# Two-sided feature net in split fp32: tile 1 divided as tile 0, another place for the last pair in seven products, two clips moved

### Which function is being tuned?

```
wh = clip(white_features @ W_ft.T, 0, 1)      # 512x5120 @ 5120x256
bh = clip(black_features @ W_ft.T, 0, 1)
x  = relu(concatenate([wh, bh], axis=1) @ W1.T + b1)   # 512 -> 32
x  = relu(x @ W2.T + b2)                               # 32 -> 32
out = (x @ W3.T + b3) * side_to_move[:, None]          # 32 -> 1
```

### What was edited?

Three things change. Tile 1 arrives and is split like tile 0: first the weights with half of white (512 columns), then the other half of white with black (768 columns), and it is worked on in four pieces instead of three. In the order of pairs, 16 becomes a C pair and 18 an S pair, so there are still eight S pairs; in the last S pair the product P2 (into c11) comes behind P6 instead of before P5. At the end the clips of blocks 0 and 1 each follow right behind their add, and the clip of block 2 stands between the two half adds of block 3.

```diff
--- before.py
+++ after.py
@@ -35,7 +35,7 @@
 
 
 
-PAIRS = "CCCCSCCSDSSDSCDSSSCC"
+PAIRS = "CCCCSCCSDSSDSCDSCSSC"
 SEVENS = [p for p, kind in enumerate(PAIRS) if kind == "S"]
 LAST = KT // 2 - 1
 SUM_BUFS = 2
@@ -54,11 +54,12 @@
 
 SINGLES = slice(P, H + BATCH)
 FINE = 4
-PIECES = [[W_COLS, slice(H, H + BATCH // 2), slice(H + BATCH // 2, H + BATCH), BLACK]] \
-    + [[W_COLS, WHITE, BLACK]] * (FINE - 1) + [[WHOLE]] * (RING - FINE)
-
-ARRIVALS = [[slice(0, H + BATCH // 2), slice(H + BATCH // 2, ROW)], [slice(0, H + BATCH), BLACK]]
-COMES_IN = [[0, 0, 1, 1], [0, 0, 1]]
+EARLY = 2
+PIECES = [[W_COLS, slice(H, H + BATCH // 2), slice(H + BATCH // 2, H + BATCH), BLACK]] * EARLY \
+    + [[W_COLS, WHITE, BLACK]] * (FINE - EARLY) + [[WHOLE]] * (RING - FINE)
+
+ARRIVALS = [[slice(0, H + BATCH // 2), slice(H + BATCH // 2, ROW)]] * EARLY
+COMES_IN = [[0, 0, 1, 1]] * EARLY
 
 PARAMS_AFTER = 2 * RING
 EXTRA = sum(len(p) for p in PIECES) - RING
@@ -121,7 +122,7 @@
     bf16 = mybir.dt.bfloat16
     ALU = mybir.AluOpType
     ACT = mybir.ActivationFunctionType
-    assert KT % RING == 0 and RING % 2 == 0 and SEVENS[0] >= RING // 2 and SEVENS[-1] < LAST - 1
+    assert KT % RING == 0 and RING % 2 == 0 and SEVENS[0] >= RING // 2 and SEVENS[-1] < LAST
 
 
     packed_v = packed.rearrange("(p t) n -> p t n", t=KT)
@@ -414,16 +415,16 @@
 
 
             whole = slice(0, BATCH)
-            add(0, whole, acc[0], 1)
-            add(1, whole, acc[1], 2)
-            clip(0, whole, 1)
-            add(2, whole, acc[2], 3)
-            clip(1, whole, 2)
-            clip(2, whole, 3)
-            for i, (cols, bank) in enumerate(last_halves):
-                add(GROUPS - 1, cols, bank, GROUPS + i)
-            for i, (cols, bank) in enumerate(last_halves):
-                clip(GROUPS - 1, cols, GROUPS + i)
+            for g in range(GROUPS - 2):
+                add(g, whole, acc[g], g + 1)
+                clip(g, whole, g + 1)
+            add(GROUPS - 2, whole, acc[GROUPS - 2], GROUPS - 1)
+            (first, first_bank), (second, second_bank) = last_halves
+            add(GROUPS - 1, first, first_bank, GROUPS)
+            clip(GROUPS - 2, whole, GROUPS - 1)
+            add(GROUPS - 1, second, second_bank, GROUPS + 1)
+            clip(GROUPS - 1, first, GROUPS)
+            clip(GROUPS - 1, second, GROUPS + 1)
 
             dve.wait_ge(l1_done, 1)
             nc.vector.tensor_scalar(l1_sb[:, :], l1_ps[:, 0:QUARTER], b1_col[:, :], 0.0,
@@ -507,8 +508,9 @@
 
                 block_product(p1, of_tile(u, UPPER), of_tile(u, WHITE), first, stop).then_inc(tile_used, 1)
                 pe.wait_ge(low_ready, split_through(v))
-
-                block_product(c11, of_tile(v, UPPER), of_tile(v, WHITE))
+                if not stop:
+
+                    block_product(c11, of_tile(v, UPPER), of_tile(v, WHITE))
 
                 pe.wait_ge(sums_low_ready, k * len(SUM_PARTS) + 1)
                 block_product(p5, of_sums(S1), of_sums(T1), first, stop)
@@ -519,8 +521,10 @@
                 if stop:
                     last.then_inc(sevens_done, 1)
 
+                    block_product(c11, of_tile(v, UPPER), of_tile(v, WHITE))
+
                 block_product(c21, of_tile(v, LOWER), of_sums(T4))
-                block_product(c12, of_sums(S4), of_tile(v, BLACK)).then_inc(tile_used, 1)
+                block_product(c12, of_sums(S4), of_tile(v, BLACK), stop=v == 2 * LAST - 1).then_inc(tile_used, 1)
 
             for s in range(FINE):
                 tile_in_pieces(s)
```

### Where does the old version spend its time?

The page is one execution under the profiler, slowest core; times in us unless marked ns, Lnnn a source line. Parts: engine busy times, 40 slices in busy tenths (PEclk is TensorE's granted clock), DMA queues, the critical chain, the costliest instruction groups (busy, mean ns, idle before and its releaser), DMA issues.

```text
span 114.4 us, 1407 instructions
## 1 busy us (share of the span) xinstructions
PE 110.5 (97%) x515; PEld 88.8 (78%) x515; DVE 102.3 (89%) x128; ACT 70.8 (62%) x69; POOL 14.2 (12%) x29
## 2 busy tenths in 40 slices
PE   5989999999999999999999999999999999999992
PEld 2668888888888888888888888888888888688860
DVE  0569799899999999999999999999999999995661
ACT  4445787689899924999905999790680898000000
POOL 2000000000015000033000027994000000000000
PEclk9999999999999999999999999999999999999998
DMA  3999999999979999999999999999990000000000
GB/s 87 336 349 397 421 423 424 409 415 414 406 222 415 289 285 287 367 426 403 229 262 412 424 406 166 229 319 400 300 382 16 0 0 0 0 0 6 0 0 1
DMA packets 7438, 29.53 MB, mean 258 GB/s; under 512 B 1264, under 2 KB 1272, under 8 KB 7432
## 3 DMA queue, kind: packets, MB, share of 16 engines
q1 hardware_dynamic: 6056, 26.22, 58.4%
q0 software_dynamic: 1376, 3.23, 15.0%
HBM read 29.45 MB, written 0.00 MB: 257 GB/s over the span
## 4 chain that ended last, share of the span: by engine, by line
DVE 47%; DMA 20%; PE 10%; ACT 9%; issue 8%; SPq 4%; DVEq 0%; ACTq 0%
DMA raw<-packed 20%; DVE sums_low L374 13%; DVE sums L322 10%; DVE low L311 8%; ACT high L266 7%; DVE sums L328 7%; PE acc L448 5%; DVE low L384 5%; PE acc L543 4%; SPq L225 2%; DVE sums L336 2%; ACT low L281 2%; SPq L223 1%; DVE low L379 1%; PE p L553 1%
## 5 line engine op out<-in xcount | busy, mean ns | idle before, releaser
L266 ACT ACTIVATE high<-raw 128x1280 fp32r<-128x1280 f32 (+3 forms) x45 | 44.6, 1030 | 8.1 <-DMA raw<-packed 8.1
L311 DVE TENSOR_TENSOR low<-raw,high 128x1280 fp32r<-128x1280 f32 (+3 forms) x33 | 30.6, 963 | 1.5 <-ACT high L266 1.0
L292 ACT ACTIVATE sums_high<-sums 128x1280 fp32r<-128x1280 f32 x16 | 20.2, 1272 | 16.7 <-DVE sums L336 14.5
L448 PE MATMUL acc<-high 128*128 128x512 f32 (+1 forms) x90 | 27.7, 389 | 0.6 <-ACT high L266 0.4
L448 PE MATMUL acc<-low,high 128*128 128x512 f32 (+1 forms) x90 | 27.3, 385 | 0.0
L448 PE MATMUL acc<-high,low 128*128 128x512 f32 (+1 forms) x90 | 27.3, 384 | 0.0
L374 DVE TENSOR_TENSOR sums_low<-sums,sums_high 128x1280 fp32r<-128x1280 f32 x16 | 23.1, 1487 | 0.0
L448 PEld LDWEIGHTS acc<-high 128*128 128x128 f32 x90 | 16.6, 189 | 5.3 <-DVE high L356 1.6
L448 PEld LDWEIGHTS acc<-high,low 128*128 128x128 f32 x90 | 16.8, 188 | 3.4
L448 PEld LDWEIGHTS acc<-low,high 128*128 128x128 f32 x90 | 16.7, 188 | 3.4
L384 DVE TENSOR_TENSOR low<-raw,high 128x2560 fp32r<-128x2560 f32 x5 | 13.9, 2820 | 0.0
(11 more groups left out here) (78 smaller groups left out, 112.1 us busy)
## 6 DMA issues: line engine op xcount, KB each, us to landing
raw<-packed SPq DMA_DIRECT2D x38, 640.0 KB, 9.3
low<-packed POOLq DMA_DIRECT2D x6, 512.0 KB, 9.7
raw<-packed SPq DMA_DIRECT2D x2, 384.0 KB, 4.4
raw<-packed SPq DMA_DIRECT2D x2, 256.0 KB, 4.3
w_sb<-w1t POOLq DMA_DIRECT2D x1, 64.0 KB, 7.6
w_diag<-w2t POOLq DMA_DIRECT2D x4, 4.0 KB, 6.4
w_diag<-w3t POOLq DMA_DIRECT2D x4, 0.1 KB, 6.4
b_col<-b POOLq DMA_DIRECT2D x4, 0.1 KB, 6.4
```

Source lines behind the costliest of these rows:

```text
L266: nc.scalar.activation(high[:, s, cols], raw[:, s, cols], ACT.Copy).then_inc(high_ready, 1)
L292: nc.scalar.activation(sums_high[:, b, cols], sums[:, b, cols], ACT.Copy).then_inc(sums_high_ready, 1)
L311: nc.vector.tensor_tensor(low[:, s, cols], raw[:, s, cols], high[:, s, cols].bitcast(f32), ALU.subtract).then_inc(low_ready, 1)
L448: return nc.tensor.matmul(acc[side * HB + hb][:, cols], w[:, s, hb * P:(hb + 1) * P], x[:, s, start + cols.start:start + cols.stop], start ...
```

### How fast was the old version?

| what | value |
|---|---|
| time, median of 3 runs | 116.28 us (115.99 to 116.39) |
| the profiled execution's own time | 116.19 us |
| its span in the profile | 114.4 us |
| TensorE (PE) busy | 110.5 us, 97% |
| VectorE (DVE) busy | 102.3 us, 89% |
| ScalarE (ACT) busy | 70.8 us, 62% |
| granted TensorE clock, mean | 0.997 |
| moved by DMA | 29.53 MB |

### What was predicted before the run?

The prediction took TensorE, busy 110.5 of 114.4 us, to set the end. Gains of 0.2 (start), 0.3 (late pairs) and 0.15 us (end) summed to 0.65 us, so 115.6 us, between 115.1 and 116.2.

### Did it help?

New time over old: 0.9969, so close to no change.

The changed kernel takes 115.75 us (115.28 to 116.13, 22 runs) where the kernel before took 116.16 us (115.68 to 116.95, 22 runs) beside it. The ratio is 0.9969 with a 95% interval of 0.9954 to 0.9983: 0.31% faster, about 0.36 us. The profiled execution took 115.40 us, its span is 113.6 us; before it was 116.19 and 114.4. This one pair of profiles is 0.79 us apart, twice what the many runs show, so the profiles give the mechanism but not the size.

The account below looks back on a forecast made before the run.

Parts of the forecast that it names:

- The premise that TensorE sets the end: Where the change acts, TensorE, busy 110.5 of 114.4 us, sets the end; each place touched is priced by itself.
- the late pairs' term: Ahead of pair 18: VectorE's late split stalls TensorE about 0.3 us; a plain pair between the sevens removes it.
- The start, 0.2 us: At tile 1's first product: a 512-column first arrival wins 0.2 of the 0.45 us that TensorE waits.
- The later second arrival: At tile 1: the second half of white comes with the larger second arrival, so part of the wait returns.
- The clips, 0.15 us: At the end: the last add, held by the clips before it, starts earlier with the clips earlier; about 0.15 us won.
- The shared sums behind the product P6: At the end: P6 ends near 101.2 instead of 96.5, four sums follow to about 103.9, the first add keeps its place.
- The sum itself: Whole kernel: the gains at start, late pairs and end add up, 0.2 + 0.3 + 0.15 = 0.65 us.
- The forecast way to a slower kernel: Last seven: VectorE 3 us late, TensorE stalls 0.6 us, sums reach adds late, about 117.0 us; chance of slower 0.07.

### Why the direction was right and the gain little over half of the forecast

The forecast was 115.6 us, a gain of 0.65 us, from three terms: 0.2 by dividing tile 1, 0.3 by the new order of the late pairs, which removes a gap of TensorE ahead of the plain pair 18, and 0.15 by the clips. Measured were 115.75 us and a gain of 0.36 us (0.31%, interval 0.17 to 0.46%); the time lies in the range of 115.1 to 116.2 us and the direction is the one forecast, but the gain is little over half of the sum. That it came even so near is luck in part, as two errors worked against each other: without the division of tile 1 the rest of the change won about 0.9 us (0.78%, interval 0.47 to 1.10%, 6 runs), twice the 0.45 us forecast for it, and on the chip where both were timed the division took back about 0.4 us where it was to win 0.2.

**The cause of the gain: VectorE no longer sets the end.** That pair 18 is split too late before, and no longer with the new order, was forecast, and the runs show it. Before, three pairs in seven products stood in a row. From the start of one pair's sums to the next VectorE needs 8.02 us, and TensorE 4.76 us for the 21 products (0.227 us each). VectorE in the kernel before, the starts of these three pairs' sums; the split of pair 18 begins 8.02 us behind the last, at 95.14:

```profile
71.08 1.22 DVE L328 TENSOR_TENSOR sums<-raw 128x1024 f32<-128x1024 f32 x1
...
79.10 1.22 DVE L328 TENSOR_TENSOR sums<-raw 128x1024 f32<-128x1024 f32 x1
...
87.12 1.22 DVE L328 TENSOR_TENSOR sums<-raw 128x1024 f32<-128x1024 f32 x1
```

With the order of pairs (and the place of the product P2) alone changed the kernel was 0.47% faster (interval 0.24 to 0.69%). Two added VectorE operations whose result nothing reads, 1.2 us together, ahead of the sums of the last pair in seven products, made the kernel before 1.04% slower (0.80 to 1.29%); with them the changed kernel was still 0.23% under the kernel before (from 0.49% under to 0.03% over), beside 0.31% without them, and its trace has no wait of TensorE for VectorE behind the first operand. So VectorE had next to no time in hand before the change, and at least these 1.2 us after it.

**The premise that TensorE sets the end: this failed for the kernel before.** The prediction started from it and priced each place by itself. But the chain that ended last in the profile of the kernel before was 47% VectorE and 10% TensorE. With the old order of pairs, when the last pair starts is set by the later of two engines.

**The size of the late pairs' term: 0.3 us was read, 0.44 us in the profile, and in another execution nothing.** The gap of 0.31 us ahead of pair 18 was read rightly; but the 24 products behind it took 5.57 us instead of 5.44, so the stall cost 0.44 us. What was missed is that the term has no fixed size. VectorE's side held the last pair at 103.59 and 103.45 us in the two traces with a gap. TensorE's side is its own start plus a constant: from the first pair in seven products (pair 4) to the last pair it needs 76.16 to 76.18 us in each of the six traces with the new order, whatever its start, and 76.18 in the one trace of the old order without a gap. Pair 4 started anywhere from 26.43 to 27.42 us. From these figures it can be estimated what the old order costs: at a start of 26.43 TensorE alone would be at the last pair at 102.59, and VectorE costs it about 0.9 us; at 27.42 it is there at 103.58, and VectorE costs it nothing. With only tile 1's division changed the traced execution was of the second kind: start at 27.34, no gap, last pair at 103.52. The profile of before, with its 26.99, lay in between. So the term is an average over starts, and the one profile could not give it.

**The start, 0.2 us: this step failed.** TensorE's 0.45 us of waiting for tile 1 was taken for a property of the kernel; it was that of one execution. In the five traces with the old division TensorE waited 0.45 us, 0.19 us and, in the other three, less than 0.1 us or not at all; tile 1's first arrival could be worked on at 7.1, 6.8 and between 6.2 and 6.6 us. With the division alone the time was 0.08% lower, interval 0.26% lower to 0.11% higher: no gain that can be measured. With all the rest of the change the division cost time: on one chip 115.32 us without it (115.11 to 115.50, 6 runs) and 115.70 us with it (115.27 to 116.09, 12 runs); ten of these twelve are slower than all six without it. Against the kernel before, the change with the division came to 0.31, 0.42 and, with P2 in its old place, 0.50%, and without it to 0.78%. Why it costs is not shown. The later second arrival can hold TensorE, as was forecast: in the first trace of the changed kernel the second half of white started 0.17 us late for it, but in the other four traces with the division 0.06 us or nothing. The first products' speed, which differs between executions of one program, moves the start by 0.6 us; whether the division bears on it stays open.

**The clips, 0.15 us: right.** The stretch from the last pair's first product to the store went from 9.23 to 9.05 us in every trace with the new order of adds and clips, 0.18 us; with the clips alone moved the time was 0.18% lower, though its interval reaches 0.04% on the other side.

**The shared sums behind the product P6: right as to the place, and P2's move was not needed.** VectorE makes these sums from the last pair in seven products and needs them for the final adds. The first add was to keep its place, and it did (1.56 us behind the last pair's first product in both profiles). With P2 put back to its old place, which makes P6 later, the first add came 0.59 us later, but the adds follow at 1.14 us when their groups are there and TensorE needs 1.36 us for each, so the last one was on time, and the kernel took 115.50 us, 0.50% under the kernel before beside it.

**The sum itself** added terms that do not add by the account above: where VectorE sets the end, what the start wins only lengthens TensorE's wait at pair 18, and what TensorE loses at its start shrinks what the new order can win. The forecast way to a slower kernel, VectorE late by 3 us at the last pair in seven products, did not come: its sums were ready 2.3 us ahead of P6, which needs them.

Two traces of the same changed program show how TensorE's start differs: 256-column products stand 0.213 us apart up to 6.8 us in one, and about 0.12 us apart from 5.5 us on in the other. The granted clock from 4.0 to 6.8 us reads 1.00 in both, the upper of its two levels (2.4 GHz). The Trainium skill, "TensorE: Matmul & The Clock Gate", section "What's actually happening", says that the same kernel runs another number of its first products at the lower clock from run to run; these two traces agree by the distances of their products, and not by the granted clock. The Trainium skill, "TensorE: Matmul & The Clock Gate", section "Back-to-back issue gap", gives, as an estimate from its formulas for an isolated gap, 213 and 109 ns for 256 columns at 1.2 and 2.4 GHz; the traces have 213 and about 120 ns. So a lower clock fits the slow products, but it is not shown.

### What carries over to other kernels?

Where two engines take turns at setting the end, a stall in one profile is the difference of two moments, and it changes with the start: compare how long each engine needs from a common early mark to a late mark in several traces before pricing the stall. A short delay put into the suspected engine shows whether that engine has time in hand, and more clearly than undoing the change: here a delay of 1.2 us cost 1.2 us before the change and nothing measurable after it, while the variants with the new order of pairs came out anywhere from 0.31% to 0.78% faster. A wait of a few tenths of a microsecond for an early transfer is not worth a change until it has been seen in more than one execution. And a change of several parts is timed with each part taken out as well: the part forecast to win 0.2 us here cost about 0.4 us on one chip, and the direct comparison of the two kernels on one chip showed it where two ratios to a third kernel overlapped.

### What did the runs show of the hardware?

TensorE's first products ran slower than its later ones for a time that differs between executions: 256-column products stood 0.213 us apart instead of about 0.12, until about 6.8 us in two of ten traces, until about 6.2 us in two more, and in the other six no longer than about 5.5 us. TensorE had been at work from 1.20 us, on zeros and then on tile 0. The granted clock of the view by stretches reads 1.00 from 4.0 to 6.8 us, the upper level, in both traces of the changed kernel, the slow and the fast one; 256 columns in 0.213 us are 1.2 columns per ns, the figure of the lower level, 1.2 GHz. So that column did not tell the two executions apart, and the distance of like products did. After a gap of about 0.3 us the next products were slower for a while, too: 24 products of 512 columns took 5.57 and 5.60 us behind a gap and 5.44 without one.
